# The last stage of a decoder layer: three partial sums added by DMAs in DRAM in place of VectorE

**Profile.** How to read it: one execution, slowest core, us unless ns; L and a number is a source line. 1 busy time by engine, 2 the same in 40 slices (tenths; PEclk the granted TensorE clock), 3 DMA queues, 4 the chain that set the end, 5 groups by cost and what they waited for, 6 DMA issues and landing times. The chain is left out here.

```text
span 1978.2 us, 50785 instructions
## 1 busy us (share of the span) xinstructions
PE 1596.8 (81%) x15118; PEld 1262.7 (64%) x15182; DVE 1457.0 (74%) x5353; ACT 1119.8 (57%) x3148; POOL 1116.9 (56%) x1696
## 2 busy tenths in 40 slices
PE   7788888888897957888888888875777579999990
PEld 4566767676676745555555555543556469999980
DVE  3678887888989865777777777756776477777763
ACT  2566766667675734676767667653333255555550
POOL 0556656566565633666666666654666336766660
PEclk9789999999999987999999999986888789999995
DMA  6100101001010010110011001004665647777769
GB/s 169 49 12 12 33 12 34 23 33 34 12 34 23 23 59 7 34 32 24 29 32 32 30 23 32 32 22 153 203 213 170 208 85 117 120 117 117 116 101 345
DMA packets 109359, 146.31 MB, mean 74 GB/s; under 512 B 12684, under 2 KB 95628, under 8 KB 108524
## 3 DMA queue, kind: packets, MB, share of 16 engines
q1 hardware_dynamic: 78508, 95.78, 16.2%
q0 software_dynamic: 28416, 40.46, 11.4%
q10 hardware_dynamic: 2304, 8.39, 1.1%
HBM read 80.47 MB, written 68.30 MB: 75 GB/s over the span
## 5 line engine op out<-in xcount | busy, mean ns | idle before, releaser
L2020 POOL TENSOR_SCALAR_AFFINE_SELECT probs<-probs 128x254 f32<-128x254 f32 (+1 forms) x1024 | 324.8, 353 | 222.6 <-ACT probs L1978 220.3
L2086 DVE CUSTOM_DVE_ANT_0 banded<-s_q,band_sb 128x192 f32<-128x192 f32 x1024 | 304.8, 354 | 116.1 <-PE s_q L1864 116.0
L877 POOL DMA_INDIRECT sum<-ring,pair_at x144 | 224.5, 1559 | 143.1 <-issue 75.9
L1516 ACT ACTIVATE prob<-s_ps,shift 128x64 f32<-128x64 f32 x512 | 152.5, 324 | 205.5 <-DVE shift L1610 205.5
L1978 ACT ACTIVATE probs<-s_k 128x384 f32<-128x384 f32 x512 | 223.2, 489 | 65.6 <-PE s_k L1869 56.8
L1535 POOL TENSOR_TENSOR prob_n<-prob,row_sum 128x512 f32<-128x512 f32 x64 | 69.0, 1078 | 207.8 <-DVE row_sum L1615 207.8
L1864 PE MATMUL s_q<-qk 32*128 32x192 f32 x1024 | 120.8, 312 | 68.2 <-DVE q L2092 49.1
L1864 PEld LDWEIGHTS s_q<-qk 32*128 32x128 f32 x1024 | 78.5, 186 | 137.3 <-DVE row_max L2086 85.7
L1442 PE MATMUL u_ps<-prob_t,kv_tok 64*64 64x64 f32 x2048 | 92.1, 232 | 61.9 <-issue 32.9
L1974 ACT ACTIVATE qk<-qk_ps,one_row_sb 128x512 fp32r<-128x512 f32 x128 | 87.9, 687 | 88.8 <-PE qk_ps L1826 88.8
L1442 PEld LDWEIGHTS u_ps<-prob_t,kv_tok 64*64 64x64 f32 x2048 | 75.2, 141 | 83.1 <-issue 80.4
(11 more groups left out here) (282 smaller groups left out, 5407.8 us busy)
## 6 DMA issues: line engine op xcount, KB each, us to landing
ring<-pair_rows SPq DMA_DIRECT2D x144, 132.5 KB
x_in<-x SPq DMA_DIRECT2D x16, 512.0 KB, 4.4
half<-sum SPq DMA_DIRECT2D x12, 512.0 KB, 15.8
half<-sum ACTq DMA_DIRECT2D x12, 512.0 KB, 16.5
w_stage<-w_experts SPq DMA_DIRECT2D x16, 352.0 KB, 5.2
x_res<-x SPq DMA_DIRECT2D x8, 512.0 KB, 3.8
x<-x_sb SPq DMA_DIRECT2D x8, 512.0 KB, 2.9
xn<-xn_sb SPq DMA_DIRECT2D x8, 512.0 KB, 2.9
```

The lines of the kernel that those rows point to most:

```text
L877: pool.indirect_dma_start(sums[u % SUMS], bass.IndirectOffsetOnAxis(ap=pair_at[:, u % UNITS:u % UNITS + 1], axis=0), y[u % RING], None, co ...
L1516: last = act.activation(prob[u % 2][:, c], s_ps[:, c], ACT.Exp, scale=ATT_SCALE, bias=shift[u % 2][:, b:b + 1], accum_out=row_sum[u % 2][: ...
L2020: last = pool.affine_select(part, part, [[0, 2], [step, count]], ALU.is_ge, zero, base=least, channel_multiplier=-step)
L2086: last = dve.tensor_tensor_reduce(banded[h % 2][:, c], s_ps[h % 2][:, c], mask_in[:, c], scale=1.0, scalar=MASKED, op0=ALU.add, op1=ALU.ma ...
```

**Timings so far.**

| | before |
|---|---|
| time, median of 3 runs | 1977.43 us |
| the profiled execution: its time, its span | 1980.21 us, 1978.2 us |
| busy share of the span: PE, VectorE, ScalarE, GpSimd | 81%, 74%, 57%, 56% |
| DMA over the span | 146.31 MB, mean 74 GB/s |
| DMA queues: q1, q10 (hardware), q0 (software), share of 16 engines | 16.2%, 1.1%, 11.4% |
| chain that ended last: DMA of `half<-sum` | 1% of the span |
| L877, GpSimd's indirect DMA that adds into a sum, x144: mean of one | 1559 ns |
| L977, L979, VectorE's additions of the last stage, x8 each: mean of one | 1226 ns, 1225 ns |
| `half<-sum`, 24 loads of 512 KB: from issue to landing, median on SyncE's and ScalarE's queue | 15.8 us, 16.5 us |
| the last load of them by the chain of waits | issued at 1941.22 us, landed at 1968.12 us |
| L979, the last addition: start, length | 1969.40 us, 1.23 us |

**Task.**

```python
x = x + attention(layernorm(x))
x = x + cross_attention(layernorm(x), ctx_2048)
x = x + ffn(layernorm(x))        # 64 x 64 x 256 float32, that is 4096 tokens x 256

# ffn: 16 experts, 4 of them for each token, and a shared expert
y = jnp.einsum('tei,edi->td', g, W2)                    # routed experts
z = jax.nn.silu(xt @ Ws1.T) * (xt @ Ws3.T) @ Ws2.T      # shared expert
return (y + z).reshape(shape)
```

**Change tried.** Each part of the output begins as a copy of the first sum, by one DMA from DRAM to DRAM (SyncE issues the even parts, ScalarE the odd ones). GpSimd waits for the copy of a part and issues a DMA that adds the second sum's part to it, for all eight parts; then, when a part's second sum has landed, one that adds the third. The SBUF buffers, the loads and stores and VectorE's work in this stage are gone. The order of the two additions for an element is different.

```diff
--- before.py
+++ after.py
@@ -61,7 +61,7 @@
 PAIR_SIGNALS = ("down_hi_done down_lo_done xt_ps_ready xt_hi_ready4 xt_lo_ready4 "
                 "pair_ready h_ready4 th_ready4 silu_ready4 g_ready4 gt_ps_ready gt_hi_ready gt_lo_ready y_ps_ready y_ready4 pe_held4 dve_held4 pool_held4 "
                 "row_in0 row_in1 row_in2 row_in3 pair_sent0 pair_sent1 pair_sent2 pair_sent3").split()
-COMBINE_SIGNALS = "halves_in0 halves_in1 halves_in2 halves_in3 halves_in4 halves_in5 halves_in6 halves_in7 stored5 stored6 two_added out_ready".split()
+COMBINE_SIGNALS = " ".join([f"copied{t} second_added{t}" for t in range(8)] + ["third_added"]).split()
 
 
 def rsqrt_steps(dve, step, y, scratch, v):
@@ -939,44 +939,30 @@
 def combine_stage(nc, sums, out):
 
     with ExitStack() as ctx:
-        def sb(name, shape, dt=F32):
-            return ctx.enter_context(nc.sbuf_tensor(name, shape, dt))
-
-        halves = [[sb(f"half{i}_{n}", [P, JT, D]) for n in range(NT)] for i in range(SUMS)]
         S = {n: ctx.enter_context(nc.semaphore(n)) for n in COMBINE_SIGNALS}
-        sum_rows = [a[0:TOKENS, :].rearrange("(t p j) d -> t p j d", j=JT, p=P) for a in sums]
-        out_rows = out.rearrange("(t p j) d -> t p j d", j=JT, p=P)
+        rows = [a[0:TOKENS, :].rearrange("(t p j) d -> t p (j d)", j=JT, p=P) for a in sums]
+        out_rows = out.rearrange("(t p j) d -> t p (j d)", j=JT, p=P)
         block = ctx.enter_context(nc.Block())
 
         @block.sync
         def _(sp):
-            for t in range(NT):
-                sp.dma_start(halves[0][t][:], sum_rows[0][t]).then_inc(S[f"halves_in{t}"], 16)
-                if t % 2 == 0:
-                    sp.dma_start(halves[2][t][:], sum_rows[2][t]).then_inc(S[f"halves_in{t}"], 16)
             for t in range(0, NT, 2):
-                sp.wait_ge(S["out_ready"], t + 1)
-                sp.dma_start(out_rows[t], halves[0][t][:]).then_inc(S["stored5"], 16)
-            sp.wait_ge(S["stored5"], NT // 2 * 16)
+                sp.dma_start(out_rows[t], rows[0][t]).then_inc(S[f"copied{t}"], 16)
 
         @block.scalar
         def _(act):
+            for t in range(1, NT, 2):
+                act.dma_start(out_rows[t], rows[0][t]).then_inc(S[f"copied{t}"], 16)
+
+        @block.gpsimd
+        def _(pool):
             for t in range(NT):
-                act.dma_start(halves[1][t][:], sum_rows[1][t]).then_inc(S[f"halves_in{t}"], 16)
-                if t % 2 == 1:
-                    act.dma_start(halves[2][t][:], sum_rows[2][t]).then_inc(S[f"halves_in{t}"], 16)
-            for t in range(1, NT, 2):
-                act.wait_ge(S["out_ready"], t + 1)
-                act.dma_start(out_rows[t], halves[0][t][:]).then_inc(S["stored6"], 16)
-            act.wait_ge(S["stored6"], NT // 2 * 16)
-
-        @block.vector
-        def _(dve):
+                pool.wait_ge(S[f"copied{t}"], 16)
+                pool.dma_start(out_rows[t], rows[1][t], accum_op=ALU.add, max_dma_last_dim=4096).then_inc(S[f"second_added{t}"], 16)
             for t in range(NT):
-                dve.wait_ge(S[f"halves_in{t}"], 16 * SUMS)
-                dve.tensor_tensor(halves[1][t][:], halves[1][t][:], halves[2][t][:], ALU.add).then_inc(S["two_added"], 1)
-                dve.wait_ge(S["two_added"], t + 1)
-                dve.tensor_tensor(halves[0][t][:], halves[0][t][:], halves[1][t][:], ALU.add).then_inc(S["out_ready"], 1)
+                pool.wait_ge(S[f"second_added{t}"], 16)
+                pool.dma_start(out_rows[t], rows[2][t], accum_op=ALU.add, max_dma_last_dim=4096).then_inc(S["third_added"], 16)
+            pool.wait_ge(S["third_added"], NT * 16)
 
 
 def expert_layout(inp):
```

**Forecast.** The last stage was taken as bound by the DMA engines: 44.5 us of adding transfers plus 10.6 us of copies make 55.1 us against 42.3 us before, all on the path to the end. Forecast 1990 us, range 1974 to 2006 us.

**Effect.** Change in run time: +0.76%.

The changed kernel takes 1993.8 us (median of 4 runs, 1992.28 to 1997.41), the kernel before in the same comparison 1979.03 us. The ratio is 1.0076, with a 95% interval of 1.0064 to 1.0088: slower, by some 15 us.

The account below looks back on a forecast made before the run.

Parts of the forecast that it names:

- DMA engines bound the stage, VectorE and GpSimd do not: Last stage: DMA engines at 403 to 425 GB/s set its time; VectorE is not the limit and GpSimd's issues hide beneath.
- GpSimd's issues were put at 1.56 us each: Last stage, changed kernel: issuing adding transfers at about 1.56 us each comes to 25 us, hidden beneath the transfers.
- The terms of the sum: Last stage: 16 adding transfers take 44.5 us and 8 copies 10.6 us, together 55.1 us against 42.3 us before.
- Adding costs 2.1 times a plain packet: Experts' stage: adding packets 126 ns against plain 60 ns; the factor applied to the last stage's 147 ns gives 309 ns.
- If an adding packet cost what a plain one does: Last stage: with adding packets priced as plain ones of their size, it would fall by a quarter, some 10 us.
- The other side: Last stage: fixed 66 ns extra per adding packet, better DRAM copies; adds 31 us, copies 8, end near 1973 us; faster: 0.18.

**Why the prediction was right, and where its steps were not.**

The prediction gave 1990 us for a measured 1993.8 us, and slower. The main cause of the measured outcome: the last stage is bound by the 16 DMA engines, and the packets of the 16 transfers that add in DRAM take 294 ns each on average, twice the 145 ns of the loads and stores they replace, for the same 4 KB of data (one small packet for eight of 4 KB is counted in each mean). So three quarters of the bytes take longer than the whole did: the stage went from 43.7 us to 57.8 us, with the DMA engines full (106% by their packets' time, at 211 GB/s in place of 412). With the last eight of the 16 additions left out, 20.0 of these 57.8 us were gone.

The lengths of the last stage take the 14.0 us apart:

| last stage | length us | difference us |
|---|---|---|
| kernel before: 24 loads, 8 stores, VectorE adds | 43.7 | |
| 8 copies in DRAM, 16 transfers into SBUF, no addition | 38.5 | -5.2 |
| the 16 transfers end in DRAM, no addition | 44.7 | +6.2 |
| the 16 transfers add: the changed kernel | 57.8 | +13.1 |

Each length is that of one profiled execution. The time of the packets gives steps of like size: the 16 transfers fill the 16 engines for 21.8 us into SBUF, 28.1 us into DRAM and 43.6 us when they add, which is +6.3 and +15.6 us. By the medians of the whole kernels, each less that of the kernel before beside it, the three steps are -7.1, +11.6 and +10.2 us, with the variation of the stages ahead in them. So the signs are sure, and the sizes to some 5 us.

- **DMA engines bound the stage, VectorE and GpSimd do not.** Right. Before, VectorE waited for loads ahead of the additions of each of the eight parts (25.7 us in all), while the DMA engines stood at 103% between 1942 and 1970 us. GpSimd's issues were put at 1.56 us each, after the indirect ones of the experts' stage. They take 0.8 to 1.1 us, 13 us in all, and hide in either case.
- **The terms of the sum: 44.5 us for the additions, 10.6 us for the copies.** The sizes nearly held. From 1942 to 1996 us the adding packets fill 80.8% of the engines, 0.808 x 54 = 43.6 us. The copies take (0.080 + 0.073) x 80 = 12.2 us by their two queues' share between 1920 and 2000 us. They were put too low: they were priced as loads and stores, and are transfers from DRAM to DRAM.
- **Adding costs 2.1 times a plain packet, taken from 1 KB packets of the experts' stage.** The total held, 294 against 145 ns, but what it was made of did not. The plain packets there went from DRAM to SBUF on a hardware queue, the adding ones from SBUF to DRAM by indirect transfers on GpSimd's queue; the factor held more differences than the adding. With the additions turned into plain copies, a packet from DRAM to DRAM took 201 ns, and adding made 294 of it: 1.46 times (over all packets of the 16 transfers 195 and 303 ns, 1.55 times). The rest, 201 against 145 ns, is DRAM at both ends: the same transfers on the same queue took 145 ns when they ended in SBUF, and still 180 ns on the hardware queues when they ended in DRAM. That these two make 2.0 together, close to a factor from smaller packets with other ends, was in part luck.
- **If an adding packet cost what a plain one does, the stage would fall by a quarter, some 10 us.** This step failed, since it priced a plain packet alike on every route. With plain copies in place of the additions the stage took 44.7 us, 1.0 us more than before, and the kernel 1984.69 us, 1.002 times the kernel before. What the saved crossing gave is lost to the slower route from DRAM to DRAM, before any adding is paid.
- **The other side: the extra time of an adding packet is a fixed 66 ns, and copies in DRAM run better than loads and stores.** Both parts are excluded at these sizes. Against a plain copy on the same route adding cost 294 - 201 = 93 ns, and the copies took 12.2 us in place of 8. With rows of 8 KB, and so half as many data packets, the additions ran at 212 GB/s as against 211, and the kernel took 1993.74 us.

The Trainium skill, in "Collectives: The Full Stack" (The bandwidth ceiling: the fold count and why AG ≠ RS ≠ AR), says of the collective ReduceScatter, whose DMAs add, that it is slower for the two source reads of the add and not for the add's cycles, and so comes to about half the bandwidth of an AllGather, whose DMAs copy. The traces here agree so far as the cost goes by bytes (twice the elements in them, as 16-bit integers, left 295 ns a packet). The size differs for these transfers: against a plain copy on the same route it was 211 to 296 GB/s, 0.71 and not a half, and here the measurement decides. That a second read is the reason is not shown here.

The Trainium skill's page "DMA: Bandwidth & Descriptors" (Issuing engines are not separate DMA queues) says that DMAs of SyncE, ScalarE and GpSimd end on the same 16 engines, and that spreading their issue saves sequencer time alone. The runs agree: with plain copies in place of the additions the last stage took 44.7 us on GpSimd's queue and 43.1 us on the two hardware queues.

**What to carry to other kernels.**

Where a stage is bound by DMA, count the time that packets keep an engine, by kind, and not the bytes that cross: here a mean packet of transfers in rows of 4 KB took 145 ns between DRAM and SBUF, 180 to 201 ns from DRAM to DRAM, and 294 ns when added in DRAM. The additions on VectorE, 16 of 1.23 us, ran beneath transfers that kept the DMA engines full (103%), and moving them into the DMA engines put them on the one resource that was full. A factor that is taken from another stage should be taken between packets that differ in one thing only, ends included.

**What the runs showed of the hardware.**

- A transfer with DRAM at both ends was slower than a load of the same bytes, whichever queue issued it: 296 GB/s on GpSimd's queue and 327 GB/s on the hardware queues, against 408 GB/s from GpSimd's queue into SBUF. The two queues differ less than these stretches: over all 16 transfers a mean packet took 195 and 189 ns. Loads alone ran at 411 GB/s and stores alone at 420 GB/s, so it takes both ends in DRAM. Why it is slower, no run shows.
- The profile's count of DRAM traffic counts an addition in DRAM like a plain copy, with no read of the destination. This is the line of the changed kernel's page:

```profile
HBM read 80.47 MB, written 76.69 MB: 79 GB/s over the span
```

  The variant that copied in place of adding shows the same two figures, and the kernel before, with 24 loads of 512 KB for the 24 transfers of after, read 80.47 MB too. The bytes of a DMA queue are those of the source alone (8.39 MB for 16 additions of 512 KB). So the cost of an addition is seen in the time of its packets, and in no byte count of the page.
